# First attention with context tokens on partitions: row maxima by transposes, row sums from a ones column

### Which function is being tuned?

```python
q = rmsnorm((x @ Wq + bq).reshape(56, 16, 128), qn_w)
k = rmsnorm((ctx @ Wk + bk).reshape(1500, 4, 128), kn_w)   # each used by 4 heads
v = (ctx @ Wv + bv).reshape(1500, 4, 128)
scores = einsum("hsd,hed->hse", q, k) / sqrt(128) + mask
probs = softmax(scores, axis=-1)
out = einsum("hse,hed->hsd", probs, v) @ Wo
# then: gated residual, ternary-weight FFN, second attention, mixture of experts
```

### What does the change do?

The scores of one pair of chunks (2 x 125 tokens on partitions) are made for the four heads of a group at once, 224 columns. VectorE adds the transposed mask and keeps a running maximum over the six pairs of a group; TensorE transposes it, VectorE reduces it to the maximum of each row, and TensorE spreads the row maxima to all partitions. GpSimd (and VectorE for eight of 24 pairs) subtracts it, ScalarE takes the exponential, and the result is at once the stationary operand of the product with the values, which have a column of ones for the row sum. Outputs are scaled by the reciprocal of the sum on ScalarE, transposed and copied. The scores run two groups (LEAD = 12 pairs) ahead of the values.

```diff
@@ TensorE
-                for k, (part, qq) in enumerate(((0, q_hi), (0, q_lo), (1, q_hi))):
-                    mm = pe.matmul(ps[m % 3][:TT, 0:SB], qq[:, 2 * u:2 * u + 2, :].rearrange("p h s -> p (h s)"),
-                                   kT[:, u // 2, part, n * SB:(n + 1) * SB], start=k == 0, stop=k == 2)
+            def scores(n):
+                gk, r = divmod(n, PAIRS)
+                if gk == 0:
+                    pe.wait_ge(kt_lo, 2 * r + 2)
+                if n >= SBANKS:
+                    pe.wait_ge(s_masked, n - SBANKS + 1)
+                for cc in range(2):
+                    cols = slice((2 * r + cc) * CH, (2 * r + cc + 1) * CH)
+                    for m, (part, qq) in enumerate(((0, q_hi), (0, q_lo), (1, q_hi))):
+                        mm = pe.matmul(ps[n % SBANKS][:CH, cc * QG:(cc + 1) * QG], kT[:, gk, part, cols],
+                                       qq[:, gk * HPG:(gk + 1) * HPG, :].rearrange("p h s -> p (h s)"), start=m == 0, stop=m == 2)
...
-                        mm = pe.matmul(ps[6 + gk % 2][:, 0:QG], V[:CH, c, gk * HD:(gk + 1) * HD], pT[r % TSETS][:, cc, :],
-                                       start=c == 0, stop=c == NC - 1)
...
-                            mm = pe.transpose(ps[T_BANKS[r % TSETS]][:CH, cc * QG + j * TT:cc * QG + (j + 1) * TT],
-                                              probs[:TT, (2 * gk + j) % 4, c * CH:(c + 1) * CH], ident[:TT, :TT])
+            def values(n):
...
+                pe.wait_ge(exp_done, n + 1)
+                for cc in range(2):
+                    c = 2 * r + cc
+                    for j in range(2):
+                        mm = pe.matmul(ps[6 + gk % 2][:TT, j * VD:(j + 1) * VD], sT[:CH, n % LEAD, cc, j * TT:(j + 1) * TT],
+                                       V[:CH, c, gk, :], start=c == 0 and j == 0, stop=c == NC - 1, skip_group_check=True)
+                mm.then_inc(pv_done, 1)
+            def turn_maxima(gk):
+                pe.wait_ge(max_run, (gk + 1) * PAIRS)
...
+                for j in range(2):
+                    mm = pe.transpose(ps[MAX_BANK][:TT, j * CH:(j + 1) * CH], top_s[:, j * TT:(j + 1) * TT], ident[:CH, :CH])
+            def spread_maxima(gk):
+                pe.wait_ge(row_max_ready, gk + 1)
...
+                for j in range(2):
+                    mm = pe.matmul(ps[SHIFT_BANK][:CH, j * TT:(j + 1) * TT], row_max[:, gk, j:j + 1].broadcast_to([TT, CH]),
+                                   ident[:TT, :TT], start=True, stop=True)
+            def turn_outputs(gk):
+                pe.wait_ge(o_scaled, gk + 1)
...
+            for n in range(2, LEAD - 3):
+                scores(n)
+            project(1, NC - 1)
+            turn_maxima(0)
+            scores(LEAD - 3)
+            spread_maxima(0)
+            scores(LEAD - 2)
+            scores(LEAD - 1)
+            for n in range(APAIRS):
+                gk, r = divmod(n, PAIRS)
+                values(n)
+                if n + LEAD < APAIRS:
+                    scores(n + LEAD)
+                if gk < NKV - 1 and r == 0:
+                    turn_maxima(gk + 1)
+                if gk < NKV - 1 and r == 1:
+                    spread_maxima(gk + 1)
+                if gk and r == 2:
+                    turn_outputs(gk - 1)
...
+                if n == 3 * PAIRS + 4:
+                    pe.wait_ge(s_masked, APAIRS)
+                    heads_out(0)
+                    heads_out(2)
+            heads_out(1)
+            turn_outputs(NKV - 1)
@@ VectorE
+            def mask_scores(n):
...
+                dve.wait_ge(s_done, n + 1)
+                if n >= LEAD:
+                    dve.wait_ge(pv_done, n - LEAD + 1)
+                dve.tensor_tensor(per_head(sT[:CH, n % LEAD]), per_head(ps[n % SBANKS]...), maskT...broadcast_to([CH, 2, HPG, S]), ALU.add)
+            def running_max(n):
...
+                dve.tensor_tensor(mx, sT[:CH, (n - 1) % LEAD] if r == 1 else mx, sT[:CH, n % LEAD], ALU.max).then_inc(max_run, 1)
+                if r == PAIRS - 1:
...
+                    dve.tensor_tensor(top_s, mx[:, 0, :], mx[:, 1, :], ALU.max).then_inc(max_run, 1)
+            for n in range(2, LEAD - 4):
+                mask_and_max(n)
+            row_maxima(0)
+            mask_and_max(LEAD - 4)
+            shift_scores(0)
+            shift_scores(1)
+            for n in range(LEAD - 3, LEAD):
+                mask_and_max(n)
+            for n in range(APAIRS):
+                gk, r = divmod(n, PAIRS)
+                if n + LEAD < APAIRS:
+                    mask_and_max(n + LEAD)
+                if gk < NKV - 1 and r == 0:
+                    row_maxima(gk + 1)
+                if gk and r == 0:
+                    sums_out(gk - 1)
+                if n > 1 and n + 2 in DVE_SHIFTS:
+                    shift_scores(n + 2)
@@ GpSimd, after round_weights(0) and (1)
+            for n in range(APAIRS):
+                if n not in DVE_SHIFTS:      # DVE_SHIFTS = (0, 1, 13, 15, 17, 19, 21, 23)
+                    shift_scores(n)          # sT -= shift[gk % 2], 125 x 448
+                if n == 2 * PAIRS - 2:
+                    round_weights(2)
@@ ScalarE
+                act.activation(sT[:CH, n % LEAD], sT[:CH, n % LEAD], ACT.Exp).then_inc(exp_done, 1)
...
+            def outputs_over_sums(gk):
+                act.wait_ge(o_recip, gk + 1)
...
+                    ins = act.activation(on[gk % 2][:, j, :], ps[6 + gk % 2][:TT, j * VD:j * VD + HD], ACT.Copy, scale=rrec[:, gk, j:j + 1])
```

More of the change, by code:

```diff
@@ L48 @@
 QG = HPG * S
-UNITS = NH // 2
 PAIRS = NC // 2
-DVE_PAIRS = ((2,), (1, 2))
+APAIRS = NKV * PAIRS
+LEAD = 2 * PAIRS
+VD = HD + 1
+SBANKS = 3
+MAX_BANK, SHIFT_BANK, TURN_BANK = 4, 5, 3
+DVE_SHIFTS = (0, 1, 13, 15, 17, 19, 21, 23)
 KV = 2 * NKV * HD
@@ L62 @@
 PSETS = 3
-TSETS = 3
-T_BANKS = (4, 5, 3)
 ESETS = 4
@@ L183, in flamingo_program @@
         ktok = at("k_tok", WQ + 512, [SLOTS, NKV * HD])
-        probs = at("probs", 0, [4, S2])
+        sT = at("scoresT", 0, [LEAD, 2, QG])
+        on = [at(f"o_rows_{n}", LEAD * 2 * QG + n * 2 * HD, [2, HD])[:TT] for n in range(2)]
+        shift_odd = at("s_shift_1", LEAD * 2 * QG + 4 * HD, [QG])[:CH]
         k1_hi = at("k1T_hi", 0, [KC, S2], F32R)
@@ L227, in flamingo_program @@
         at = area("area_pT", 2 * 2 * QG)
-        pT = [at(f"probsT_{n}", 2 * n * QG, [2, QG])[:CH] for n in range(TSETS - 1)]
+        mx = at("s_max", 0, [2, QG])[:CH]
+        top_s = at("s_max_of_pairs", 2 * QG, [QG])[:CH]
+        shift = [at("s_shift_0", 3 * QG, [QG])[:CH], shift_odd]
         p.append(at("p1_last", 0, [2, KC * QR])[:, :, :])
@@ L334, in flamingo_program, with shifts_before @@
         block = ctx.enter_context(nc.Block())
[L337 removed]
         groups = [(i, min(i + TG, NT)) for i in range(0, NT, TG)]
         experts_for = lambda grp: -(-min(HE, grp[1] * P) // EH)
[L342 to L345 removed]
+        def shifts_before(n, on_vector):
+            return sum((i in DVE_SHIFTS) == on_vector for i in range(n))
         def inter_columns(m):
             return ps[IT_BANKS[m]][:, 0:2 * P].rearrange("p (j a s) -> p j a s", a=2, s=TP)
[L351 to L353 removed]
         @block.sync
@@ L482, in _, with shift_scores, round_weights @@
             pool.memset(oT[:, :, :], 0.0).then_inc(oT_set, 1)
-            for k in range(3):
+            pool.wait_ge(wabs_ready, 2)
+            pool.memset(V[:CH, :, :, HD:], 1.0).then_inc(v_ones_set, 1)
+            def shift_scores(n):
+                gk = n // PAIRS
+                pool.wait_ge(shift_copied, gk + 1)
+                pool.tensor_tensor(sT[:CH, n % LEAD], sT[:CH, n % LEAD], shift[gk % 2].unsqueeze(1).broadcast_to([CH, 2, QG]),
+                                   ALU.subtract).then_inc(s_shifted, 1)
+            def round_weights(k):
                 w = f_raw[:, k % 2, :]
@@ L548, in values_out @@
                 act.wait_ge(v_done, c + 1)
-                act.copy(V[:CH, c, :], ps[2 + c % 2][:CH, :]).then_inc(v_copied, 1)
+                act.copy(V[:CH, c, :, 0:HD], ps[2 + c % 2][:CH, :].rearrange("p (g d) -> p g d", g=NKV)).then_inc(v_copied, 1)
             for c in range(NC):
@@ L585, in _ @@
             act.activation(gate[:, :], gate_raw[:, :], ACT.Tanh).then_inc(gate_ready, 1)
[L588 to L596, removed]
@@ L598, in _, with shift_out @@
-            exp(0)
-            exp(1)
-            values_out(NC - 1)
[L601 to L611, removed]
+            def shift_out(gk):
+                act.wait_ge(shift_done, gk + 1)
+                if gk == 0:
+                    act.wait_ge(s_shifted1, shifts_before(PAIRS, True))
+                elif gk >= 2:
+                    act.wait_ge(s_shifted, shifts_before((gk - 1) * PAIRS, False))
+                    act.wait_ge(s_shifted1, shifts_before((gk - 1) * PAIRS, True))
+                act.copy(shift[gk % 2], ps[SHIFT_BANK][:CH, 0:QG]).then_inc(shift_copied, 1)
@@ new lines, in exp @@
+            def exp(n):
+                if n in DVE_SHIFTS:
```

(155 more changed lines are left out.)

57 lines of the change are left out of this document (21 added, 36 removed).

### What did one profiled run look like?

The page is one execution under the profiler, slowest core; times in us unless marked ns, Lnnn a source line. Parts: engine busy times, 40 slices in busy tenths (PEclk is TensorE's granted clock), DMA queues, the critical chain, the costliest instruction groups (busy, mean ns, idle before and its releaser), DMA issues.

```text
span 177.5 us, 3927 instructions; the slowest of 8 cores (176.6 to 177.5 us)
## 1 busy us (share of the span) xinstructions
PE 173.1 (98%) x1601; PEld 137.6 (78%) x1601; DVE 119.3 (67%) x335; ACT 92.1 (52%) x146; POOL 39.9 (23%) x45
## 2 busy tenths in 40 slices
PE   7999999999999999999999999999999999999994
PEld 7678876487877798997999887888788864237993
DVE  0496887789999996849863176865788566796000
ACT  3484465378984699590972424743698701002220
POOL 0007987738860090000400020001000002000000
DMA  6799999800000293699818999929400049700000
GB/s 149 189 295 324 307 339 244 200 17 2 4 0 0 66 270 142 203 292 279 288 66 185 304 278 302 279 66 237 90 4 4 4 135 268 279 0 0 4 0 17
DMA packets 14387, 27.19 MB, mean 153 GB/s; under 512 B 767, under 2 KB 11441, under 8 KB 13346
## 3 DMA queue, kind: packets, MB, share of 16 engines
q1 hardware_dynamic: 13866, 26.59, 51.5%
q10 hardware_dynamic: 504, 0.35, 1.0%
HBM read 26.88 MB, written 0.06 MB: 152 GB/s over the span
## 4 chain that ended last, share of the span: by engine, by line
PE 88%; DMA 5%; ACT 4%; DVE 1%; issue 1%; SPq 0%
PE psum L722 16%; PE psum L772 10%; PE psum L1109 6%; PE psum L1083 6%; PE psum L1008 5%; PE psum L904 5%; PE psum L704 5%; PE psum L825 5%; DMA wo<-in_L_Wo 5%; PE psum L918 5%; PE psum L1022 4%; PE psum L786 3%; PE psum L836 3%; PE psum L734 3%; PE psum L745 2%; PE psum L1094 2%
## 5 line engine op out<-in xcount | busy, mean ns | idle before, releaser
L473 POOL TENSOR_TENSOR k_r<-k_var,minus_half 125x4 f32<-125x4 f32 x12 | 14.1, 1175 | 19.4 <-DVE k_var L1210 19.3
L772 PE MATMUL psum<-kT_hi_lo,qT_hi 128*112 128x500 f32 x48 | 16.5, 401 | 0.3 <-issue 0.2
L722 PE MATMUL psum<-w_hi,ctx_hi 128*125 128x512 f32 x40 | 16.7, 417 | 0.0
L1254 DVE CUSTOM_DVE_ANT_0 probs<-psum,mask 112x500 f32<-112x500 f32 x24 | 15.7, 674 | 0.4 <-issue 0.4
L722 PE MATMUL psum<-w_lo,ctx_hi 128*125 128x512 f32 x40 | 15.8, 395 | 0.0
L722 PE MATMUL psum<-w_hi,ctx_lo 128*125 128x512 f32 x40 | 15.8, 394 | 0.0
L825 PE MATMUL psum<-probsT,v 125*128 125x224 f32 x64 | 14.3, 357 | 0.0
L558 ACT ACTIVATE k_sq<-k_tok 125x512 f32<-125x512 f32 x12 | 7.5, 632 | 12.1 <-DVE k_tok L1191 12.1
L590 ACT ACTIVATE probs<-probs,s_neg_max 112x1500 f32<-112x1500 f32 x8 | 12.3, 1546 | 2.3 <-DVE s_neg_max L1259 2.3
L488 POOL TENSOR_SCALAR f_w_raw<-f_w_raw,w_scale 128x2048 f32<-128x2048 f32 x3 | 6.7, 2234 | 30.3 <-DVE w_scale L1184 30.3
L596 ACT COPY probsT<-psum 125x448 f32<-125x448 f32 x13 | 6.6, 530 | 13.2 <-PE psum L836 13.2
(11 more groups left out here) (250 smaller groups left out, 403.5 us busy)
## 6 DMA issues: line engine op xcount, KB each, us to landing
e_w<-in_e_w SPq DMA_DIRECT2D x5, 1024.0 KB, 9.5
e_w<-in_e_w SPq DMA_DIRECT2D x6, 768.0 KB, 13.0
wq<-in_L_Wq SPq DMA_DIRECT2D x1, 2048.0 KB, 15.5
wo<-in_L_Wo SPq DMA_DIRECT2D x4, 512.0 KB, 8.3
e_b<-in_e_b SPq DMA_DIRECT2D x2, 748.0 KB, 9.1
e_w<-in_e_w SPq DMA_DIRECT2D x2, 640.0 KB, 12.5
ctx_raw<-in_ctxT SPq DMA_DIRECT2D x5, 250.0 KB, 9.3
w_raw<-in_w_kv SPq DMA_DIRECT2D x4, 256.0 KB, 6.6
```

Source lines behind the costliest of these rows:

```text
L473: pool.tensor_tensor(r, kvar[:, c % SLOTS, :], mhalf[:CH, 0:NKV], ALU.pow).then_inc(kr_ready, 1)
L722: mm = pe.matmul(ps[2 * kv + c % 2][:CH, :], t[:, c // PC, kc, c % PC * CH:(c % PC + 1) * CH], w[:, kc, kv * NKV * HD:(kv + 1) * NKV * HD] ...
L772: mm = pe.matmul(ps[m % 3][:TT, 0:SB], qq[:, 2 * u:2 * u + 2, :].rearrange("p h s -> p (h s)"), kT[:, u // 2, part, n * SB:(n + 1) * SB], ...
L1254: dve.tensor_tensor_reduce(out=probs[:TT, u % 4, n * SB:(n + 1) * SB], in0=ps[m % 3][:TT, 0:SB], in1=mask[:TT, n * SB:(n + 1) * SB], scale ...
```

### How fast was the old version?

| | |
|---|---|
| median of 3 runs | 179.59 us (179.45 to 179.94) |
| profiled execution: its own time | 179.56 us |
| profiled execution: span of the slowest core | 177.5 us (cores 176.6 to 177.5) |
| busy, TensorE | 173.1 us, 98% |
| busy, VectorE | 119.3 us, 67% |
| busy, ScalarE | 92.1 us, 52% |
| busy, GpSimd | 39.9 us, 23% |
| chain that ended last | TensorE 88%, DMA 5%, ScalarE 4%, VectorE 1% |
| granted TensorE clock | 0.999 to 1.0 on all cores |

### Faster or slower?

Change in run time: +19.9%.

The changed kernel takes 215.07 us (median of 4 runs, 214.88 to 215.97) against 179.61 us before: the ratio is 1.199, with a 95% interval of 1.197 to 1.201. It is 35.5 us slower. Where the executions of one kernel fell into faster and slower ones, a ratio compares the faster ones only.

What follows compares the result with a forecast made beforehand. TensorE, never idle from first scores to the first attention's output projection, was taken to set the time. Its 5.8 us saving against eight us idle behind VectorE made 2.2 us slower: 181.8 us, range 177.3 to 185.5.

Steps and rivals of the forecast that it cites:

- TensorE's work: First scores to first attention's output projection: scores 16.3 to 14.8 us, values 18.3 to 21.1, probability transposes gone; 5.8 us less.
- An SBUF-only pass at 448 elements should pace at about 0.57 us.: VectorE's running maxima before the first exponential: priced from 1211 ns for 1024 elements, about 0.57 us each.
- GpSimd's subtractions run ahead of need.: Subtraction of maxima before the exponentials in the first attention: GpSimd finishes early enough, no wait counted.
- Eight us of waits, at full clock.: TensorE idle behind VectorE: 3.5 us before first values product, 2.5 at second group's maxima, 1 at groups three and four, 1 at end.
- The way to the other side.: Strongest case against the forecast: score products and VectorE's passes pipeline closer, ending at 177.5 us; chance of faster 0.30.
- the first wait: TensorE before the first values product, which starts near 63.7 us: about 3.5 us idle.
- The chance for "faster": Whole kernel: probability given to a time lower by over 0.3%, 0.30.

### Why was the prediction wrong?

The prediction said 181.8 us: TensorE's work shrinks by 5.8 us, VectorE makes it wait 8 us. The measured time is 215.07. The direction was right, the size was not: the waits were taken too short, and what they do to TensorE's clock was left out of the sum.

**Main cause.** The row maxima put VectorE ahead of TensorE, GpSimd's work in SBUF stretches that chain, and TensorE, which never waited there before, waits; the waits bring its clock down. With the waits filled by idle products, and nothing else changed, the kernel took 194.6 us: 20.5 of the 35.5 us are the clock, 15.0 are waits at full clock. As the idle products cost something themselves (some 3 us in a kernel without GpSimd's work, where cores with and without them can be compared), the clock's share is rather more than that. The changed kernel's own trace says the same: TensorE idle for 13.6 us, its products 11.4 us longer in the first attention, although at full clock they are some 5 us cheaper, and 11.0 us more behind it. In spans of cores at full clock the steps are:

| kernel | span at clock 0.998 to 1.0 | step |
|---|---|---|
| before | 176.4 to 177.7 us | |
| new layout, no maxima, no subtraction | 176.7 to 178.0 us | 0 |
| with maxima, no subtraction, GpSimd silent | 184.4 to 184.8 us | +7 |
| the whole change, waits filled | 192.0 to 193.0 us | +8 |
| the whole change (not at full clock: mean 0.84 to 0.86) | 210.7 to 214.2 us | +20 |

The step of +7 is the chain of maxima itself, with its turning and spreading on TensorE (and with the first two weights rounded on ScalarE). The one of +8 holds the contention and the subtractions together, which were not taken apart further, and the idle products' own cost: with idle products on both sides the step was 5 us.

**TensorE's work.** This held. Score products came at 0.108 us (0.103 forecast), the values product at 0.110 per record (0.110). But even with this saving and with no maxima at all the kernel gained nothing: TensorE waited 5.1 us for exponentials, 4.5 us of it because a 2 us pass of ScalarE over an FFN weight stood before an exponential that a product reads at once. The prediction did not look at ScalarE.

**"An SBUF-only pass at 448 elements should pace at about 0.57 us."** Right only while GpSimd is silent. There the maximum took 0.61 us, the next pass started 0.53 us behind its start, and the first values product started at 63.1 us; the forecast was 63.7, and TensorE's waits up to there were 1.0 us where 3.5 were forecast. In the changed kernel the first two maxima took 2.12 and 1.85 us beside GpSimd's rounding, later ones 0.75 to 1.4 beside its subtractions, and the first values product started at 68.3 us. TensorE's waits up to there came to 4.1 us; that the start was 4.6 us later than forecast is for the larger part the clock, which stood at 0.5 from 58 to 64 us. The masked add, whose scores come from PSUM, stayed at 0.62 us on average in both. The row used for the price, 1211 ns for 1024 elements, was of a pass that had started before GpSimd's next one; it was GpSimd that took longer. That was to be seen in the timeline of the kernel before (start us, us):

```profile
44.94 1.21 DVE L1234 TENSOR_TENSOR q<-q,q_r 128x1024 f32<-128x1024 f32 x1
45.11 1.91 POOL L473 TENSOR_TENSOR k_r<-k_var,minus_half 125x4 f32<-125x4 f32 x1
```

GpSimd's power of 125x4 elements, 1.00 us at its shortest, took 1.91 us and ended 0.87 us after VectorE's pass. The Trainium skill's page "SBUF — State Buffer", section "Who interferes with whom", says that a VectorE instruction with two SBUF inputs contends with a GpSimd instruction that reads SBUF, and one with at most one SBUF input does not; this trace agrees: the maximum, with two SBUF inputs, took 0.6 us alone and 1.85 and 2.12 us beside GpSimd, and the add with one input in PSUM 0.62 us in both.

**"GpSimd's subtractions run ahead of need."** This failed. They took 1.1 to 1.6 us each (four from 67.76 in 5.96 us), ScalarE waited 5.5 us for them, and they stretched the second group's maxima: TensorE waited 4.0 us there, where 2.5 were forecast. With the subtractions left out and GpSimd silent that wait was 1.0 us.

**Eight us of waits, at full clock.** This is the step that failed most. At full clock the kernel was 15 us slower although TensorE's products had become some 5 us cheaper, so the waits, with the idle products' own cost, were worth about 20 us against 8; in the changed kernel's own trace, where the slow products hide a part of them, TensorE was idle for 13.6 us. And the sum never priced what a waiting TensorE does to its clock. In the changed kernel it fell to 0.5 (1.2 GHz) at 57 us, after TensorE had been idle for most of 55 to 57 us, and again at 74 us after an idle stretch of 4 us, and each time the products that followed took up to twice as long. The stretches of the slowest core (length, busy us of TensorE, its weight loads, VectorE, ScalarE and GpSimd, then the granted clock, DMA share and GB/s):

```profile
55.00:58.00 3.00, 1.26 (x8) 0.81 (x6) 3.00 (x3) 2.00 (x1) 3.00 (x2) 0.90 0.00 0
58.00:61.00 3.00, 1.91 (x9) 1.91 (x10) 2.90 (x6) 0.00 (x0) 0.03 (x1) 0.50 0.00 0
...
70.00:73.00 3.00, 0.05 (x1) 0.00 (x0) 2.79 (x4) 0.00 (x0) 3.00 (x3) 1.00 1.01 289
76.00:78.00 2.00, 2.00 (x12) 2.00 (x11) 0.62 (x1) 0.00 (x0) 0.00 (x0) 0.54 0.98 247
...
82.00:86.00 4.00, 4.00 (x33) 4.00 (x32) 3.36 (x6) 0.68 (x3) 3.21 (x3) 0.81 1.06 340
```

From 82 us on the clock stood at 0.81 wherever it was not at 0.5, to the end of the kernel, with TensorE busy 83 of the last 86 us. That alone was 11 us behind the first attention.

**The way to the other side.** The prediction let the time end at 177.5 us if only the first wait stayed and half of the rest. By its own numbers that is 3.5 + 2.25 = 5.75 us of waits against 5.8 saved, which ends at 179.5. The chance for "faster" had less behind it than it seems.

**What stays open.** What exactly sets the 0.81 off. The changed kernel had it on all eight cores in all four runs; kernels with fewer waits had it on some pairs of cores; with the waits filled no core's clock (means 0.991 to 1.0) shows it in eight runs of two kernels. The kernel before, run beside all of these, kept 0.998 or more on every core, so the 0.81 comes with the kernel and not with the chip at that time. But two kernels with waits, one with the weights rounded on ScalarE (one run) and one with subtractions left out (four runs), kept mean clocks of 0.965 to 0.991, and in their profiled executions no core stood at 0.81 for as long as 2 us. And 0.81 does not grow out of the 0.5: with the maxima kept and the subtractions left out, cores 0 to 3 of one execution went from 1.0 to 0.81 at 101 to 102 us without having been at 0.5. So filling the waits with products of ones prevented it here; waits do not always bring it, and whether products of other data would prevent it too was not tried. The Trainium skill's page "TensorE: Matmul & The Clock Gate", section "Seeing it yourself", describes a peak-current limiter that takes a whole die to 13/16, 81.2%, once three of its cores run dense matmuls. The value agrees with the 0.81 here. The condition does not: before the change eight cores kept TensorE 98% busy at 1.0, and where some cores fell here, they fell in pairs.

### What carries over to other kernels?

Where TensorE is the engine that never waits, a change that shortens its work and places another engine's chain ahead of it must be priced at the waits and at what they do to the clock; here the clock cost more than the waits at full clock did. Work given to GpSimd beside VectorE is not free: look at every VectorE pass with two SBUF operands in the same stretch, and take its price from a row where GpSimd was busy. When a change is meant to save work on the busiest engine, first run the cheapest version of it, with everything added left out: here it would have shown at once that the layout alone gains nothing.

### What did the runs show of the hardware?

- The same maximum of two 125x448 f32 tiles in SBUF took 0.61 us with GpSimd silent, 0.75 to 1.4 us beside its tensor-tensor subtractions, 1.85 and 2.12 us beside its 128x2048 roundings; the masked add from PSUM was 0.60 to 0.62 us throughout.
- The granted clock has a value of 0.81 beside 0.5 and 1.0. In the profiled executions of four kernels 20 cores reached it. In the changed kernel they went to 0.5 behind later waits and back to 0.81; none of the 20 came back to 1.0 up to the end of the kernel.
- It struck neighbouring pairs of cores (0 and 1, 2 and 3, and so on) together: in one execution cores 6 and 7 had mean clocks of 0.906 and 0.905 and the other six 0.989 to 1.0.
- Idle f32 products of ones in the waits kept the clock at 0.998 to 1.0 and made a kernel 20.5 us faster with 14 us more of TensorE work in it.
